# Query path and cross-attention in one block, with the key weights split beside the query path's last products

## What was changed

Both parts share one block of instructions. The functions of the query path's engines are no longer decorated but handed to cross-attention, which calls each at the head of its own engine's function. ScalarE's and VectorE's get a function `beside`, called at the end of each step v with v - 28. Through it ScalarE rounds the four parts of the key weights at the end of steps 28 to 31 and the first context tiles at step 32; VectorE forms the four low parts at steps 29 to 32. GpSimd's low part of the first context tiles stands behind its share of the query path as before. The identity and the ones are still rounded behind the query path, but TensorE waits for them only at step 12 of phase 0. Three waits replace the block's end ahead of the first query's rounding, and one ahead of the first load of the context's rows. The two constants that GpSimd sets for cross-attention are set ahead of its query path.

```diff
                         act.wait_ge(qp_mm, m + 1)
                         act.activation(q_prime(m), ps[:, 6, 0:UW], ACT.Copy).then_inc(qp_taken[0], 1)
-
-        @block.vector
-        def _(dve):
+                beside(v - V)
+
+        def vector(dve, beside):
             link = linker(dve, dve_chain)
             dve.tensor_tensor(gqk[:, :], gains[:, 0:1], gains[:, 1:2], ALU.mult).then_inc(gains_ready, 1)
...
                     if m % 2 == 1:
                         dve.wait_ge(qp_mm, m + 1)
                         dve.tensor_copy(q_prime(m), ps[:, 7, 0:UW]).then_inc(qp_taken[1], 1)
+                beside(v - V)
+
+        path = Arrays()
+        path.sync, path.tensor, path.gpsimd, path.scalar, path.vector = sync, tensor, gpsimd, scalar, vector
+        path.q_mm, path.qp_mm, path.qp_taken, path.x1_stored = q_mm, qp_mm, qp_taken, x1_stored
+        path.projects, path.products = V, PRODUCTS * QUARTERS
+        return path
...
+                if ph.b == -1:
+                    sp.wait_ge(query.q_mm, query.projects)
...
+            query.sync(sp)
             sp.dma_start(ident_in, a.ident).then_inc(ident_loaded, 16)
             each_phase(sp, body, 12)
...
+            query.gpsimd(pool)
             split_low(Phase(0), 0)
...
+            def beside(c):
+
+                if 0 <= c < 4:
+                    if c == 0:
+                        act.wait_ge(wk_loaded, 16)
+                    part = slice(c * 512, (c + 1) * 512)
+                    act.activation(wk_hi[:, part], wk_in[:, part], ACT.Copy).then_inc(wk_hi_ready, 1)
+                if c == 4:
+                    split_high(Phase(0), 0)
+
+            query.scalar(act, beside)
             act.wait_ge(ident_loaded, 16)
             act.activation(ident[:, :], ident_in, ACT.Copy).then_inc(ident_ready, 1)
             act.wait_ge(ones_set, 2)
             act.activation(ones_r[:, :], ones[:, :], ACT.Copy).then_inc(ones_r_set, 1)
-            act.wait_ge(wk_loaded, 16)
-            split_high(Phase(0), 0)
-            for c in range(4):
-                part = slice(c * 512, (c + 1) * 512)
-                act.activation(wk_hi[:, part], wk_in[:, part], ACT.Copy).then_inc(wk_hi_ready, 1)
+            act.wait_ge(query.x1_stored, 16)
+            act.wait_ge(query.qp_mm, query.products)
+            act.wait_ge(query.qp_taken[1], query.products // 2)
             q_high(Phase(0), 0)
             each_phase(act, body, 14)
...
+            def beside(c):
+
+                if 1 <= c <= 4:
+                    part = slice((c - 1) * 512, c * 512)
+                    dve.wait_ge(wk_hi_ready, c)
+                    dve.tensor_tensor(wk_lo[:, part], wk_in[:, part], wk_hi[:, part].bitcast(F32), ALU.subtract
+                                      ).then_inc(wk_lo_ready, 1)
+
+            query.vector(dve, beside)
             dve.wait_ge(ones_set, 2)
             dve.tensor_scalar(max_ps[0:KP, UW:UW + 1], ones[:, :], HALF * RMS_EPS, None, ALU.mult
                               ).then_inc(eps_set, 1)
             dve.wait_ge(eps_set, 1)
-            dve.wait_ge(wk_loaded, 16)
-            for c in range(4):
-                part = slice(c * 512, (c + 1) * 512)
-                dve.wait_ge(wk_hi_ready, c + 1)
-                dve.tensor_tensor(wk_lo[:, part], wk_in[:, part], wk_hi[:, part].bitcast(F32), ALU.subtract
-                                  ).then_inc(wk_lo_ready, 1)
             each_phase(dve, body, 14)
...
+                    if ph.b == 0 and j == KT:
+                        pe.wait_ge(ones_set, 2)
+                        pe.wait_ge(ident_ready, 1)
+                        pe.wait_ge(ones_r_set, 1)
...
-            pe.wait_ge(ones_set, 2)
-            pe.wait_ge(ident_ready, 1)
-            pe.wait_ge(ones_r_set, 1)
+            query.tensor(pe)
             each_phase(pe, body, 14)
```

More of the change, by code:

```diff
@@ L41 @@
 TABLES = "natural_log_exp_and_others"
+class Arrays:
+    pass
 def overlay(nc, name, shape, dt=F32):
@@ L516, in _, with query_path @@
                 turn_x1(n)
-def query_path(nc, a, ident, gains, x1T_hi, x1T_lo, qo, wk_parts, xq_lo, wk_in, ctxT_in, wk_loaded, ctxT_loaded,
+def query_path(nc, outer, a, ident, gains, x1T_hi, x1T_lo, qo, wk_parts, xq_lo, wk_in, ctxT_in, wk_loaded, ctxT_loaded,
                x_nat, vo_stored):
@@ L528, in sem @@
         def sem(name):
-            return ctx.enter_context(nc.semaphore(name))
+            return outer.enter_context(nc.semaphore(name))
         QH = 4
@@ L556, in query_path @@
         qp_taken = [sem("xq_qp_taken_act"), sem("xq_qp_taken_dve")]
-        block = ctx.enter_context(nc.Block())
         QUARTERS = XH // QH
@@ L581, in q_prime, with sync @@
             return qo[:, QH * quarter + g, half * UW:(half + 1) * UW]
-        @block.sync
-        def _(sp):
+        def sync(sp):
             for i in range(QUARTERS):
@@ L595, in _, with tensor @@
             sp.wait_ge(vo_stored, 32)
-        @block.tensor
-        def _(pe):
+        def tensor(pe):
             def project(v):
@@ L637, in _, with gpsimd @@
                     project_to_ctx(m)
-        @block.gpsimd
-        def _(pool):
+        def gpsimd(pool):
             pool.memset(c15[:, :], 1.5).then_inc(c15_set, 1)
@@ L657, in _, with scalar @@
                                        ).then_inc(wq_lo_ready, 1)
-        @block.scalar
-        def _(act):
+        def scalar(act, beside):
             act.wait_ge(gains_ready, 1)
@@ L886, in cross_attention @@
 def cross_attention(nc, a, qo, wk_parts, ctxT_in, ctxT_lo, probs, probs_r, wk_in, wk_loaded, ctxT_loaded, vo, vo_loaded,
-                    late, early_ps):
+                    late, early_ps, query):
     ctx = ExitStack()
@@ L1628, in _ @@
                 mm.then_inc(y_mm, 1)
-class Arrays:
-    pass
 def overlay_after(nc, space, name, shape):
@@ L1688, in program @@
                 self_attention(nc, a, ident, gains, x_nat, xT, yT, x1T_hi, x1T_lo, qo, wk_parts, xq_lo, vo_stored)
-                query_path(nc, a, ident, gains, x1T_hi, x1T_lo, qo, wk_parts, xq_lo, wk_in, ctxT_in, wk_loaded,
-                           ctxT_loaded, x_nat, vo_stored)
+                query = query_path(nc, ctx, a, ident, gains, x1T_hi, x1T_lo, qo, wk_parts, xq_lo, wk_in, ctxT_in, wk_loaded,
+                                   ctxT_loaded, x_nat, vo_stored)
             cross_attention(nc, a, qo, wk_parts, ctxT_in, ctxT_lo, probs, probs_r, wk_in, wk_loaded, ctxT_loaded, vo, vo_loaded,
-                            late, early_ps)
+                            late, early_ps, query)
         hT_hi = outer.enter_context(nc.sbuf_tensor("hT_hi", [P, FF // P, TOK], F32R))
```

## The computation

```python
x = layernorm(x + self_attention(x))             # 16 heads of 16, causal
# cross-attention, 16 heads of 128, over 1500 context rows of width 128 for each sequence
q = rmsnorm((x @ Wq).reshape(B, Sq, H, D)) * gq
k = rmsnorm((ctx @ Wk).reshape(B, Skv, H, D)) * gk
v = (ctx @ Wv).reshape(B, Skv, H, D)
attn = softmax(einsum('bqhd,bkhd->bhqk', q, k) / sqrt(D))
x = layernorm(x + einsum('bhqk,bkhd->bqhd', attn, v).reshape(B, Sq, H * D) @ Wo)
x = layernorm(x + gelu(x @ proj1.T + b1) @ proj2.T + b2)
```

## Where the time went without the edit

| what | value |
|---|---|
| median of 3 runs | 1362.12 us (1360.58 to 1363.41) |
| profiled execution, its time | 1365.66 us |
| profiled execution, span | 1363.8 us |
| TensorE busy | 1321.3 us (97%) |
| VectorE busy | 1104.1 us (81%) |
| ScalarE busy | 1026.5 us (75%) |
| GpSimd busy | 1040.8 us (76%) |
| last six products of the query path: start, length | 155.62 us, 5.14 us |
| first key projection starts at | 165.79 us |

### Its profile

How to read it: one execution, slowest core, us unless ns; L and a number is a source line. 1 busy time by engine, 2 the same in 40 slices (tenths; PEclk the granted TensorE clock), 3 DMA queues, 4 the chain that set the end, 5 groups by cost and what they waited for, 6 DMA issues and landing times. The chain is left out here.

```text
span 1363.8 us, 25118 instructions
## 1 busy us (share of the span) xinstructions
PE 1321.3 (97%) x6366; PEld 1041.6 (76%) x6366; DVE 1104.1 (81%) x1742; ACT 1026.5 (75%) x3157; POOL 1040.8 (76%) x926
## 2 busy tenths in 40 slices
PE   8889899999999999999999999999999999999878
PEld 4667578777777777777777777777777777778667
DVE  5766589888888888888888888888888888875275
ACT  2557688888888888888888888888888888843342
POOL 3733212898989898989898989898989898998840
PEclk9799999999999999999999999999999999999979
DMA  7040000101010101010100000000000010010200
GB/s 246 32 166 1 25 1 9 38 12 35 13 35 13 36 12 34 12 35 12 34 15 32 16 30 19 29 20 26 24 23 27 19 31 16 18 68 25 71 0 28
DMA packets 28012, 45.59 MB, mean 33 GB/s; under 512 B 2720, under 2 KB 23840, under 8 KB 27120
## 3 DMA queue, kind: packets, MB, share of 16 engines
q1 hardware_dynamic: 27168, 44.25, 9.9%
q10 hardware_dynamic: 720, 0.10, 0.0%
HBM read 40.41 MB, written 3.93 MB: 33 GB/s over the span
## 5 line engine op out<-in xcount | busy, mean ns | idle before, releaser
L1302 PE MATMUL xa_k_ps<-wk_parts,xa_ctxT_hi 128*125 128x512 f32 x768 | 377.1, 491 | 6.1 <-DVE wk_parts L1295 5.0
L1245 DVE TENSOR_REDUCE xa_ss<-xa_sq 125x6 f32<-125x768 f32 x360 | 339.4, 943 | 1.0 <-ACT xa_sq L1183 1.0
L1233 DVE TENSOR_TENSOR xa_scores<-xa_s_ps,xa_rk 125x448 f32<-125x448 f32 x384 | 238.5, 621 | 99.8 <-PE xa_s_ps L1304 98.0
L1303 PE MATMUL xa_k_ps<-wk_parts,xa_ctxT_hi 128*125 128x512 f32 x768 | 304.1, 396 | 0.0
L1304 PE MATMUL xa_k_ps<-wk_parts,ctxT_lo 128*125 128x512 f32 x768 | 303.1, 395 | 0.0
L1095 POOL TENSOR_TENSOR xa_den<-probs,xa_den 125x896 f32<-125x896 f32 x128 | 272.2, 2126 | 0.0
L1168 ACT ACTIVATE probs<-xa_scores 125x896 f32<-125x896 f32 x192 | 183.6, 956 | 105.2 <-POOL xa_scores L1084 39.3
L1148 ACT ACTIVATE xa_sq<-xa_k_ps 125x512 f32<-125x512 f32 x360 | 212.2, 589 | 42.3 <-PE xa_k_ps L1304 21.8
L1182 ACT ACTIVATE xa_k_ps<-xa_k_ps 125x128 f32<-125x128 f32 x720 | 189.2, 263 | 30.7 <-PE xa_k_ps L1304 28.6
L1387 PE MATMUL xa_o_ps<-probs,xa_ctx_nat 125*128 125x448 f32 x448 | 205.4, 539 | 0.0
L1084 POOL TENSOR_TENSOR xa_scores<-xa_scores,xa_gmax 125x896 f32<-125x896 f32 x96 | 203.9, 2124 | 0.1
(11 more groups left out here) (186 smaller groups left out, 2364.7 us busy)
## 6 DMA issues: line engine op xcount, KB each, us to landing
xa_ctx_nat<-in_ctx SPq DMA_DIRECT2D x16, 750.0 KB
ctxT_in<-in_ctxT SPq DMA_DIRECT2D x84, 125.0 KB, 2.1
qo<-in_xq_w SPq DMA_DIRECT2D x1, 2048.0 KB, 11.0
qo<-in_xo_w SPq DMA_DIRECT2D x1, 2048.0 KB, 19.0
vo_scratch<-qo SPq DMA_DIRECT2D x2, 1024.0 KB, 5.0
vo<-vo_scratch SPq DMA_DIRECT2D x1, 2048.0 KB, 9.2
ctxT_in<-in_ctxT SPq DMA_DIRECT2D x2, 750.0 KB, 8.9
xq_wkT<-in_xk_wT SPq DMA_DIRECT2D x4, 256.0 KB, 4.3
```

Of the source, the lines that this page charges most:

```text
L1233: dve.tensor_tensor(scores[0:KP, j, :, :], raw, key_scale, ALU.mult).then_inc(s_taken, 1)
L1245: dve.tensor_reduce(ss[:, i // 2, UH * (i % 2):UH * (i % 2) + vector_heads(of)], squares(of, i).rearrange("p (g d) -> p g d", d=XD), AX.X, ...
L1302: pe.matmul(out, l_hi, r_hi, start=first, stop=False)
L1303: pe.matmul(out, l_hi, r_lo, start=False, stop=False)
```

## Measured

Run time stayed within half a per cent, down by 0.29%.

The kernel after took 1358.14 us (median of 7 runs, 1356.68 to 1360.36), the kernel before 1362.12 us (7 runs beside them, 1360.58 to 1363.97). The ratio is 0.9971, 95% interval 0.9959 to 0.9983, so 2.3 to 5.6 us less. A second comparison of the same two programs, further down, gave 0.9955 (0.9937 to 0.9972).

The account below looks back on a forecast made before the run. It took a start-up chain, not any engine, to bound the kernel there: 5.0 us of gap plus 2.3 of slow clock, less 0.5 and 0.8, net 6.0 off 1362.1, so 1356.1 us, 8 in 10 between 1353.8 and 1358.8.

Parts of the forecast that it names:

- a clock that drops all the same: Key projections after the query path: if the granted clock falls even without the gap, about 1358.5 us and not 1356.1.
- The gap lies on the path and gives 5.0 us: TensorE between query path and key projections: 5.02 us of waiting goes; the first projection follows the last product almost at once.
- a chain of splits: In the gap ScalarE splits context tile and key weights (four copies, 2.18 us), VectorE forms low parts, TensorE waits.
- If the gap takes the clock down, 2.3 us more: Behind the gap the clock is 0.50, 11 matmuls in 4.80 us; without the gap it should not drop.
- 0.5 us on the products: Last query path products: ScalarE copies, 0.55 us each, stand ahead of evictions and may push the last product some 0.5 us.
- 0.8 us of waiting for banks: Key projections: ScalarE rounds identity and first query, takes first key squares late; estimated 0.8 us waiting for the projections' banks.
- nothing behind the start-up was thought to change: Cross-attention after its start-up: the forecast has no term for the loop or its jumps.
- The prediction's 6.0 us: Whole kernel: net gain after what is given back, 6.0 us off 1362.1, to 1356.1 us.

Follow-up runs that it names:

- the second occasion: The kernel after again, no edit, for a second trace and ratio: 1357.77 us (6 runs), ratio 0.9955 (0.9937 to 0.9972).

## Review

### Why the prediction was right in direction and 2 us too low

The prediction was 1356.1 us, in a range of 1353.8 to 1358.8, with 0.90 for faster by over 0.2%. Measured were 1358.14 us, 4.0 us less than before (2.3 to 5.6), and 1357.77 us on the second occasion, 0.9955 of before. The measured time lies near the 1358.5 us that the prediction gave for a clock that drops all the same, but by chance: the clock did not drop.

**Main cause.** The kernel is faster because a start-up gap on TensorE between the query path and the key projections, 5.02 us, is gone, and with it the half clock behind it. From the last high-by-high matmul of the query projection to the first score matmul the kernel before took 52.54 us in each of two traces, the kernel after 45.62 and 45.61 us: 6.9 us less in both traces of it.

**The gap lies on the path and gives 5.0 us.** Right. The first key projection starts 5.31 us earlier, counted from that same matmul (10.78 us and not 16.09). The prediction read the gap as a chain of splits, the copies that make the high and low parts. The runs show that over half of the gap was something else. ScalarE waited 3.04 us for the identity, whose load began only when the query path's block had ended, and the splits stood behind that. With one block and the splits still behind the query path (1359.33 us), the gap was 1.80 us, and the stretch 3.9 us shorter than before. With two blocks and merely the splits moved ahead of the identity (1360.82 us), the gap was 2.98 us, and the stretch 3.0 us shorter. Placing the splits beside the products, on top of the one block, brought the remaining 3.0 us: 1.8 us of gap, and most of the rest by the slow clock behind it.

**If the gap takes the clock down, 2.3 us more.** Right, and shown apart from all else: with idle TensorE given products that nothing reads (1360.15 us), the first key projection came as late as before, the granted clock was 1.00 and not 0.50, and the stretch was 2.3 us shorter. The Trainium skill, page "TensorE: Matmul & The Clock Gate", section on the clock gate, says that the clock follows how busy TensorE has lately been and has two levels, half and full. The trace agrees: 11 matmuls in 4.80 us behind the gap, 23 in 4.80 us without it.

**Given back, 0.5 us on the products and 0.8 us of waiting for banks.** The prediction took off 0.5 us for splits that stand ahead of evictions among the last products, and 0.8 us for ScalarE, which comes late to the key projections. Both are too high. From the last high-by-high matmul to the end of the products it is 11.30 us and not 11.06, so 0.24 us. From the second key projection matmul to the first score it is 34.25 us, against 33.95 us in the kernel with the gap filled, whose clock is 1.00 as well: 0.3 us, which is at most what ScalarE's late start costs. The first key projection matmul starts 0.5 us before the modelled end of the last product and is itself some 0.3 us longer for it, which gives 0.2 us more. So the stretch gave 6.9 us and not 6.0.

**The step that failed: nothing behind the start-up was thought to change.** In cross-attention's loop VectorE stands still at every jump back, for 2.62 to 3.13 us in kernels of two blocks, as the kernel before has, and 3.11 to 3.50 us in those of one. At five jumps that costs the kernels of one block 1.5 to 1.9 us, the others 0.0 to 0.3 us, so about 1.5 us come back. From the first score matmul to the last row maximum of phase 14, which takes in all five jumps, it is 996.2 to 996.5 us in four traces with two blocks and 997.6 to 998.0 us in three with one. The kernel of one block with the splits put back is among the three, so the merge costs this and not the place of the splits. The difference to expect is then 6.9 - 1.5 = 5.4 us. It lies within both intervals, 2.3 to 5.6 us and 3.8 to 8.6 us (0.28% and 0.63% of 1364.23). The prediction's 6.0 us came close to that partly by luck: 0.9 us too little for the start-up and 1.5 us too much behind it have opposite signs.

**What stays open.** The traces show what the longer standstill goes with, and not why. At each of 35 jumps the instruction queue moved five packets of 8 KB, and VectorE went on 1.88 to 2.00 us after the third had ended; that packet took 0.35 to 0.42 us in kernels of two blocks and 0.64 to 0.94 us in those of one. The Trainium skill, page "Runtime: NRT & Kernel Launch", section "Instruction fetch mechanics", says that a taken branch to a place outside the instructions held near the engine must fetch them first. The trace agrees, with a standstill of about 3 us and five packets at each jump. Why the third packet is slower in one block was not tried; that it is the place of the loop in the program is a guess. That the first comparison showed 4.0 us and not 5.4 is within scatter: the time ahead of the last high-by-high matmul alone ran from 146.3 to 150.0 us in seven traces, over work that no edit was meant to change, and the kernel before against itself gave 1.0005 with an interval of 0.0016 either way.

### What to carry to other kernels

Look at what an engine waits for first behind a block's end: here a 64 KB load that was needed much later stood ahead of the copies that TensorE waited for, and moving the wait for it behind them took 3 of the 6.9 us off the start-up stretch. Price a gap on TensorE together with the matmuls at half clock behind it: 5.0 us of idle time cost 7.2. Where a change moves code ahead of a loop, look at the loop's jumps as well: here five of them took back 1.5 us. For a change of some 0.3% measure a stretch between two fixed instructions in several traces, since medians moved by more than 1 us for the same program.

### What the runs showed that I had not expected

- A gap of 1.80 us, behind products at a clock of 1.00, was enough for a clock of 0.59 over the next 2.40 us. Filled so that no single stop was over 0.98 us, the gap left the clock at 1.00.
- The jump back of a loop is not free: VectorE stood still for about 3 us at each, in every kernel, while instructions were fetched, and merging the block that runs ahead of the loop moved it from 2.8 to 3.0 us (means of five jumps) to 3.3 us. TensorE went on working through most of it.
- An unchanged stretch that ends at the last query projection took from 146.3 to 150.0 us in seven traces. From 40 to 60 us the granted clock was 0.80 in both traces of the kernel before, 0.95 in the first of the kernel after and 0.99 where the stretch was shortest. The clock does not order them all: it was 0.75 in the trace with 149.3 us.
